# One-hot scatter sums: distances written by ScalarE, columns 8 bytes apart, 48 matmuls in a row

### Which function is being tuned?

```python
inv = jax.lax.rsqrt(jnp.mean(x * x, axis=-1, keepdims=True) + EPS)
x_norm = x * inv * norm_w
q = (x_norm @ wq).reshape(B, T, HEADS, 2, DIM_KEY)
sim = jnp.einsum('bthpd,hkpd->pbthk', q, keys)
s1, i1 = jax.lax.top_k(sim[0], K)
s2, i2 = jax.lax.top_k(sim[1], K)
all_idx = (i1[..., :, None] * NUM_KEYS + i2[..., None, :]).reshape(B, T, HEADS, K * K)
all_scores = (s1[..., :, None] + s2[..., None, :]).reshape(B, T, HEADS, K * K)
final_scores, pk = jax.lax.top_k(all_scores, K)
final_idx = jnp.take_along_axis(all_idx, pk, axis=-1)
hidden = jnp.einsum('btd,bthkd->bthk', x_norm, expert_down[final_idx])
hidden = jax.nn.gelu(hidden, approximate=False) * jax.nn.relu(final_scores)
out = jnp.einsum('bthk,bthkd->btd', hidden, expert_up[final_idx])
```

### What was edited?

ACT no longer copies the places: for each of a step's 16 tokens it writes the row of numbers 0 to 127 minus the token's low place, with one activation whose bias is a column, and DVE compares the 128x2048 result with the constant 0. The tiles of the high part and of its products are laid out in sets of 4 tokens, so that the 32 columns that a matmul reads lie 4 elements (8 bytes) apart and not 16 elements (32 bytes). PE runs all 48 matmuls of a step before `outputs`.

```diff
-            spread(i, k, range(0, SUB // 2))
+            spread(i, k, range(SUB))
             if i > 0:
                 outputs(i - 1, k)
-            spread(i, k, range(SUB // 2, SUB))
...
-                x = e.matmul(banks[:, B_G + n, t * NC:(t + 1) * NC], m.lo[n][:, t, :], m.hw[n][:, part, :, t],
+                x = e.matmul(banks[:, B_G + n, t * NC:(t + 1) * NC], m.lo[n][:, t, :],
+                             m.hw[n][:, part].rearrange("p (g c t) -> p g c t", c=NC, t=SET)[:, t // SET, :, t % SET],
                              start=(part == 0), stop=(part == 2))
...
-        if step > 0:
+        if step == 0:
+            e.wait_ge(s["iotax_ready"], 1)
+        else:
             e.wait_ge(s["lo_made"], step)
-        e.copy(m.placed, bcast(m.turn[i % 2][:, 1, k * SUB:(k + 1) * SUB], "p (t o) -> p t o", [P, SUB, P], o=1)
-               ).then_inc(s["lo_places"], 1)
+        for t in range(SUB):
+            x = e.activation(m.offs[:, t, :], m.iota_lo, ACT.Identity, bias=m.lo_off[i % 2][:, k * SUB + t:k * SUB + t + 1])
+        x.then_inc(s["lo_places"], 1)
...
-        e.copy(m.wpart[i % 2][:, 0, :], banks[:, B_TR, 0:P])
-        e.copy(m.turn[i % 2].rearrange("p a n -> p (a n)"), banks[:, B_TR, P:3 * P]).then_inc(s["turn_copied"], 1)
+        e.copy(m.wpart[i % 2][:, :, 0, :], banks[:, B_TR, 0:P].rearrange("p (k t) -> p k t", t=SUB))
+        e.copy(m.hi_place[i % 2], banks[:, B_TR, P:2 * P])
+        e.mul(m.lo_off[i % 2], banks[:, B_TR, 2 * P:3 * P], -1.0).then_inc(s["turn_copied"], 1)
...
-        e.tensor_tensor(m.hi[n], m.iota_hi, bcast(m.turn[i % 2][:, 0, cols], "p (o t) -> p o t", [P, NC, SUB], o=1),
+        e.tensor_tensor(m.hi[n].rearrange("p g (c t) -> p g c t", t=SET),
+                        bcast(m.iota_hi, "p (o c t) -> p o c t", [P, SUB // SET, NC, SET], o=1, t=SET),
+                        bcast(m.hi_place[i % 2][:, cols], "p (g o t) -> p g o t", [P, SUB // SET, NC, SET], o=1, t=SET),
                         ALU.is_equal).then_inc(*own.up())
         e.wait_ge(s["lo_places"], step + 1)
-        e.tensor_tensor(m.lo[n], m.placed, bcast(m.iota_lo, "p (o a) -> p o a", [P, SUB, P], o=1), ALU.is_equal
-                        ).then_inc(s["lo_made"], 1)
+        e.tensor_scalar(m.lo[n], m.offs, 0.0, None, ALU.is_equal).then_inc(s["lo_made"], 1)
         e.wait_ge(own.sem, own.n)
-        e.tensor_tensor(m.hw[n], bcast(m.hi[n], "p (o a) t -> p o a t", [P, 3, NC, SUB], o=1),
-                        bcast(m.wpart[i % 2][:, :, cols], "p m (o t) -> p m o t", [P, 3, NC, SUB], o=1), ALU.mult
+        e.tensor_tensor(m.hw[n].rearrange("p m (g c t) -> p m g c t", c=NC, t=SET),
+                        bcast(m.hi[n].rearrange("p g n -> p (g n)"), "p (o n) -> p o n", [P, 3, NC * SUB], o=1),
+                        bcast(m.wpart[i % 2][:, k], "p m (g o t) -> p m g o t", [P, 3, SUB // SET, NC, SET], o=1, t=SET), ALU.mult
                         ).then_inc(s["hot_ready"], 1)
```

More of the change, by code:

```diff
@@ L34 @@
 NG = TOK // 512
-NC, G2, SUB = PE_N // P, 2 * P, 16
+NC, G2, SUB, SET = PE_N // P, 2 * P, 16, 4
 GROUPS = TOK // G2
@@ L196, in memory @@
     m.xnT = carve(KD, TOK)
-    m.placed = carve(P * SUB // 2).bitcast(BF16).rearrange("p (t a) -> p t a", t=SUB)
-    m.iota_hi = m.iotag[:, :, :].rearrange("p j e -> p (j e)")[:, 0:NC * SUB // 2].bitcast(BF16).rearrange("p (a t) -> p a t", t=SUB)
+    m.offs = carve(P * SUB // 2).bitcast(BF16).rearrange("p (t a) -> p t a", t=SUB)
+    m.iota_hi = m.iotag[:, :, :].rearrange("p j e -> p (j e)")[:, 0:NC * SET // 2].bitcast(BF16)
     m.iota_lo = m.iotap[:, 0:P // 2].bitcast(BF16)
@@ L204, in memory @@
         m.lo.append(attf[:, o:o + 1024].bitcast(BF16).rearrange("p (t a) -> p t a", t=SUB))
-        m.hi.append(attf[:, o + 1024:o + 1280].bitcast(BF16).rearrange("p (a t) -> p a t", t=SUB))
-        m.hw.append(attf[:, o + 1280:o + 2048].bitcast(BF16).rearrange("p (m a t) -> p m a t", m=3, t=SUB))
+        m.hi.append(attf[:, o + 1024:o + 1280].bitcast(BF16).rearrange("p (g n) -> p g n", g=SUB // SET))
+        m.hw.append(attf[:, o + 1280:o + 2048].bitcast(BF16).rearrange("p (m n) -> p m n", m=3))
     m.sims, m.rest = [m.ht[0][:, :], m.tokens4[:, :]], m.ht[1][:, :]
@@ L228, in memory @@
     m.bh = lk[:, 2176:2304]
-    m.turn = [m.xg[0][:, n * P:(n + 1) * P].bitcast(BF16).rearrange("p (a n) -> p a n", a=2) for n in range(2)]
-    m.wpart = [m.xg[1 + n][:, 0:P * 3 // 2].bitcast(BF16).rearrange("p (a n) -> p a n", a=3) for n in range(2)]
+    m.hi_place = [m.xg[0][:, n * P // 2:(n + 1) * P // 2].bitcast(BF16) for n in range(2)]
+    m.lo_off = [m.xg[0][:, P:2 * P], m.iotag[:, :, :].rearrange("p j e -> p (j e)")[:, P:2 * P]]
+    m.wpart = [m.xg[1 + n][:, 0:P * 3 // 2].bitcast(BF16).rearrange("p (k m t) -> p k m t", m=3, t=SUB) for n in range(2)]
     m.wres = s0[:, 768:1024].rearrange("p (a n) -> p a n", a=2)
@@ L1371, in iotax_pool @@
     e.wait_ge(s["y1_done"], GT)
-    e.iota(m.iota_hi, [[1, NC], [0, SUB]], base=0, channel_multiplier=0, allow_small_or_imprecise_dtypes=True)
+    e.iota(m.iota_hi, [[1, NC], [0, SET]], base=0, channel_multiplier=0, allow_small_or_imprecise_dtypes=True)
     e.iota(m.iota_lo, [[1, P]], base=0, channel_multiplier=0, allow_small_or_imprecise_dtypes=True).then_inc(s["iotax_ready"], 1)
@@ L1522, in rest_parts_dve @@
     wpart = m.wpart[i % 2]
+    by_step = lambda a: a.rearrange("p (k t) -> p k t", t=SUB)
     e.wait_ge(s["turn_copied"], i + 1)
-    e.tensor_tensor(m.wres[:, 0, :], m.banks[:, B_TR, 0:P], wpart[:, 0, :], ALU.subtract).then_inc(s["rest_taken"], 1)
+    e.tensor_tensor(by_step(m.wres[:, 0, :]), by_step(m.banks[:, B_TR, 0:P]), wpart[:, :, 0, :], ALU.subtract).then_inc(s["rest_taken"], 1)
     yield
     e.wait_ge(s["rest_taken"], i + 1)
-    e.tensor_copy(wpart[:, 1, :], m.wres[:, 0, :]).then_inc(*own.up())
+    e.tensor_copy(wpart[:, :, 1, :], by_step(m.wres[:, 0, :])).then_inc(*own.up())
     made = own.n
@@ L1530, in rest_parts_dve @@
     e.wait_ge(own.sem, made)
-    e.tensor_tensor(m.wres[:, 1, :], m.wres[:, 0, :], wpart[:, 1, :], ALU.subtract).then_inc(*own.up())
+    e.tensor_tensor(by_step(m.wres[:, 1, :]), by_step(m.wres[:, 0, :]), wpart[:, :, 1, :], ALU.subtract).then_inc(*own.up())
     made = own.n
@@ L1534, in rest_parts_dve @@
     e.wait_ge(own.sem, made)
-    e.tensor_copy(wpart[:, 2, :], m.wres[:, 1, :]).then_inc(s["kept"], 1)
+    e.tensor_copy(wpart[:, :, 2, :], by_step(m.wres[:, 1, :])).then_inc(s["kept"], 1)
 def advance(work, n):
```

### Where does the old version spend its time?

The page is one execution under the profiler, slowest core; times in us unless marked ns, Lnnn a source line. Parts: engine busy times, 40 slices in busy tenths (PEclk is TensorE's granted clock), DMA queues, the critical chain, the costliest instruction groups (busy, mean ns, idle before and its releaser), DMA issues.

```text
span 1944.3 us, 41256 instructions
## 1 busy us (share of the span) xinstructions
PE 1734.6 (89%) x15248; PEld 1538.6 (79%) x15248; DVE 1284.6 (66%) x5267; ACT 649.6 (33%) x1562; POOL 140.6 (7%) x167
## 2 busy tenths in 40 slices
PE   7876779999963999998458999999999999999999
PEld 3444569999953999998247888888889888888988
DVE  5994521111125232332599999999999999999973
ACT  4884123332331111111333333333333333333331
POOL 0000011111051111110500000000000000000000
PEclk9996579999965999999767999999999999999989
DMA  6000355555455677775520000000000000000000
GB/s 213 12 1 12 100 181 187 197 179 180 168 177 188 196 246 253 256 258 183 183 80 1 2 4 4 5 2 4 4 5 4 4 1 4 4 4 4 5 4 6
DMA packets 91004, 171.33 MB, mean 88 GB/s; under 512 B 7989, under 2 KB 43701, under 8 KB 90422
## 3 DMA queue, kind: packets, MB, share of 16 engines
q1 hardware_dynamic: 83990, 150.07, 23.0%
q0 software_dynamic: 6816, 18.62, 3.2%
HBM read 152.15 MB, written 16.52 MB: 87 GB/s over the span
## 4 chain that ended last, share of the span: by engine, by line
PE 47%; DVE 38%; issue 2%; DMA 2%; POOL 1%; ACT 1%; DVEq 0%; POOLq 0%
PE banks L1140 11%; PE banks L888 7%; PE banks L872 7%; PE banks L1593 5%; DVE att L1681 5%; PE banks L1558 4%; DVE att L1684 4%; PE banks L1165 3%; DVE hs L1426 3%; PE banks L1573 3%; DVE weights L1692 3%; DVE hs L1421 2%; DVE hs L1413 2%; DVE ybias L1471 2%; DVE weights L1467 2%
## 5 line engine op out<-in xcount | busy, mean ns | idle before, releaser
L1593 PEld LDWEIGHTS banks<-att 128*128 128x128 bf16 x6144 | 387.5, 116 | 46.3 <-issue 17.9
L1593 PE MATMUL banks<-att 128*128 128x32 bf16 x6144 | 407.6, 239 | 9.7 <-DVE att L1684 9.6
L1637 ACT COPY weights<-xg 128x2048 bf16<-128x2048 bf16 x128 | 242.8, 1897 | 376.9 <-DVE att L1681 376.9
L1573 PE MATMUL banks<-weights 128*128 128x128 f32 x2048 | 268.7, 288 | 0.8 <-ACT weights L1307 0.8
L1558 PE MATMUL banks<-weights 128*128 128x256 f32 x1024 | 260.5, 401 | 9.3 <-DVE weights L1692 9.3
L1573 PEld LDWEIGHTS banks<-weights 128*128 128x128 f32 x2048 | 252.2, 201 | 1.2 <-issue 1.2
L1558 PEld LDWEIGHTS banks<-weights 128*128 128x128 f32 x1024 | 193.6, 199 | 33.5 <-DVE weights L1692 11.1
L1681 DVE TENSOR_TENSOR att<-weights,iotap 128x2048 bf16<-128x2048 bf16 x128 | 156.3, 1221 | 1.0 <-ACT weights L1637 1.0
L940 ACT ACTIVATE ht<-banks,bcol 128x128 f32<-128x128 f32 x312 | 88.9, 368 | 186.1 <-PE banks L888 186.0
L888 PEld LDWEIGHTS banks<-tokens,weights 128*128 128x128 f32 x1248 | 147.8, 195 | 3.7 <-DVE tokens L907 1.0
L888 PE MATMUL banks<-tokens,weights 128*128 128x128 f32 x1248 | 148.3, 278 | 1.1 <-DVE tokens L907 0.6
(11 more groups left out here) (243 smaller groups left out, 2229.1 us busy)
## 6 DMA issues: line engine op xcount, KB each, us to landing
weights<-in_w1T SPq DMA_DIRECT2D x39, 1024.0 KB, 5.0
weights<-in_W SPq DMA_DIRECT2D x39, 1024.0 KB, 6.5
weights<-in_W SPq DMA_DIRECT2D x47, 512.0 KB, 3.9
rows_out<-ys SPq DMA_DIRECT2D x78, 128.0 KB, 1.7
weights<-in_w2T SPq DMA_DIRECT2D x8, 1024.0 KB, 11.2
weights<-in_downT SPq DMA_DIRECT2D x4, 1024.0 KB, 5.6
weights<-in_up SPq DMA_DIRECT2D x4, 1024.0 KB, 9.4
weights<-in_xT SPq DMA_DIRECT2D x4, 512.0 KB, 4.4
```

Source lines behind the costliest of these rows:

```text
L1573: x = e.matmul(banks[:, b, h * P:(h + 1) * P], m.downT[:, c, (CQ * q + h) * P:(CQ * q + h + 1) * P], m.xnT[:, c, i * P:(i + 1) * P], start ...
L1593: x = e.matmul(banks[:, B_G + n, t * NC:(t + 1) * NC], m.lo[n][:, t, :], m.hw[n][:, part, :, t], start=(part == 0), stop=(part == 2))
L1637: e.copy(m.placed, bcast(m.turn[i % 2][:, 1, k * SUB:(k + 1) * SUB], "p (t o) -> p t o", [P, SUB, P], o=1)).then_inc(s["lo_places"], 1)
```

### How long did it take before?

| what | value |
|---|---|
| median of three runs | 1939.61 us |
| profiled execution, its own time | 1945.54 us |
| its span | 1944.3 us |
| PE, DVE, ACT busy over the span | 89%, 66%, 33% |
| 1400 to 1700 us: PE, DVE, ACT busy of 300 us | 293.88, 296.99, 110.83 us |
| the same stretch, granted TensorE clock | 0.98 |
| 1891 to 1928 us (last steps): PE, DVE, ACT busy of 37 us | 36.22, 19.95, 9.55 us |
| one group of 8 steps, by the chain (1485.61 to 1543.39 us) | 57.8 us |
| DVE comparison of low places (L1681) | 128 x 1222 ns |
| ACT copy of places (L1637) | 128 x 1897 ns |
| ACT gelu (L1628) | 128 x 595 ns |

### What was expected?

The prediction took DVE and PE to share the limit, with DVE setting the end after the change. Its sum was 1939.6 - 56 (comparison) + 6 (ACT at the start and in the last steps) = 1890 us, range 1870 to 1920.

### Faster or slower?

New time over old: 0.986, so faster.

The changed kernel takes 1913.76 us (median of 4 runs, 1910.9 to 1916.14), 27 us less than the 1941.11 us of the kernel before on the same chips: ratio 0.986, 95% interval 0.9839 to 0.9881. That is clear of the noise, but less than the 2% from which this document calls a kernel faster and not the same. The profiled execution took 1910.9 us, its span is 1909.6 us.

What follows compares the result with a forecast made beforehand.

Steps and rivals of the forecast that it cites:

- Both engines must give way: From about 1050 to 1868 us DVE (296.99 of 300 us busy) and PE (293.88) share the limit; a gain needs both quicker.
- The 60 ns of a matmul are the price of columns 32 bytes apart: PE's scatter: 60 ns is the stride's price; at 8 bytes, 48 matmuls save 1 us or more, PE about 6 us a step.
- The unbroken order saves nothing: PE's scatter: running all 48 matmuls in a row saves nothing by itself, as the halves already follow without a gap.
- The comparison falls by 0.32 to 0.53 us, 0.5 taken: DVE's comparison, 1.22 us, falls to 0.90 or 0.69 us; 0.5 taken over 112 steps, 56 us saved.
- The products in sets of 4 cost the same: The products, laid out in sets of 4, should cost the same as before.
- ACT's 4.8 us with gelu hide in a step of 6.7 us: ACT's 16 activations take about 4.2 us instead of 1.9, with gelu 4.8 of a 6.7 us step: hidden.
- +3 us at the start: At the start, where two places come in a row, ACT's longer work shows: +3 us.
- +3 us in the last steps: In the last 8 steps PE needs 4.7 us or less and ACT nearly 5: +3 us.
- The strongest way to the other side: PE gets less clock; single-buffered ACT delays the comparison 0.5 us or more each step: about 1950 us; slower given 0.09.

### Why was the prediction right, and where it missed?

The forecast was 1890 us in a range of 1870 to 1920; the time is 1913.76 us, inside the range and 6 us from its slow end. The direction held, and so did the account of what VectorE and TensorE would do. The size did not: 27 us (1.4%) came where about 50 were forecast. The forecast gave 0.85 to a faster kernel and 0.06 to one that stays the same; with the line between them at 2%, the outcome that it thought unlikely is the one that came. That the time still lies in the range is in part luck: the sum has no term for the loss in the middle groups, and the range is not worked out from one.

**Main cause of the outcome.** Before, VectorE (DVE, 297 of 300 us busy) and TensorE (PE, 294) limited a group of 8 steps together, at 57.8 us. The change relieves both. DVE's comparison went from 1.222 to 0.686 us, and the 48 matmuls of a step from 2.88 to 1.53 us. That would have made the group 57.78 - 8 x 0.536 = 53.5 us. It became 55.9, because in one step of each group DVE waits 2.3 us for ScalarE (ACT): ACT now needs 4.8 us for its 16 activations, has one buffer to write to, and DVE has only 2.6 us of other work there. With ACT writing into a tile of which there are two, and nothing else changed, the kernel took 1868.41 us and a group in the middle 53.5 us. So the wait for a single buffer was worth 45 us, more than the change itself brought.

Point by point:

- *Both engines must give way.* Right. With ACT's copy and the old comparison put back, and only the part on TensorE kept (columns 8 bytes apart, 48 matmuls in a row), the groups in the middle stayed at 57.8 us, and the kernel took 1918.94 us, most of its gain at the start and in the last steps. With the columns 32 bytes apart again and all else of the change kept, it took 1948.25 us against 1944.21 for the kernel before measured beside it, with TensorE busy all the time: 55.3 us of work a group at full clock, by the chain, and 57.0 or 58.7 with the one or two stretches at half clock that a group had.
- *The 60 ns of a matmul are the price of columns 32 bytes apart.* Right: at 8 bytes 32 ns (48 in 1.53 us), back at 32 bytes 60 ns (48 in 2.88 us), from the same tile. It saved 1.35 us a step where 1 us or more was forecast, and TensorE was busy 6.1 us a step (260 of 300 us), where about 6 was forecast. The forecast took this from a row of 39 adjacent columns at 39 ns each. The Trainium skill, "SBUF — State Buffer", section "Door 1: The DMA port swizzle", says that reads which stay at least twice in a 16-byte line go at full speed; 8 bytes apart is two to a line. The runs agree in that 8 bytes is the quicker; whether it is as quick as adjacent columns, no run here shows.
- *The unbroken order saves nothing.* Right as far as it was tried: with the two halves of 24 put back the kernel took 1913.35 us. TensorE had idle time in both, so this does not show the order's worth where TensorE is full.
- *The comparison falls by 0.32 to 0.53 us, 0.5 taken.* Right at the upper end: it fell by 0.54 us, 4.3 us in 8 steps, and the group that two buffers allow is 4.3 us shorter than before. The slope of a larger operation with a constant gave 0.90 us for it and was too dear; half the slope of the two-tensor form gave 0.69. The Trainium skill, "VectorE: DVE Perf Modes", section "The perf-mode tier table (the rule you actually need)", has 693 ns for `tensor_scalar` and 1224 ns for `tensor_tensor` at 2048 bf16 elements; the trace has 686 and 1222.
- *The products in sets of 4 cost the same.* Right: 950 ns, 955 before.
- *ACT's 4.8 us with gelu hide in a step of 6.7 us.* This is the step that failed. The price was low (16 activations forecast at 4.2 us, 4.8 measured, starting 0.29 us apart and not 0.26; 5.4 us with gelu). The larger error was to compare ACT's work with the mean step. DVE's steps are uneven, as the selections are dealt out to them by quota: the time between one comparison and the next is 8.6 us in the longest step (1487.32 to 1495.89 us in the chain of the changed kernel) and would be 3.2 us in the shortest, as the run with two buffers shows. A single buffer hands nothing over from a long step to a short one. By the run with two buffers it cost 36.4 us over the 15 groups, 2.4 us in each of the last 13 and 4.9 us in the first, where the forecast had 3 us at the start and nothing for the rest.
- *+3 us at the start.* About right: the first group is 4.2 us longer than before.
- *+3 us in the last steps.* It came to 0.1 us (69.0 us behind the last transpose, 68.9 before), and that is luck, as two larger terms cancel. TensorE's quicker matmuls alone were worth 15.6 us (53.3 us with the old copy and comparison put back), and ACT took all of it back: a step there is 4.8 us of activations and 0.7 us of comparison in turn. Even with two buffers ACT sets that step, at 4.67 us where TensorE needs 3.35, and 61.5 us remain. The forecast had seen ACT but counted neither the gain that it would eat nor the comparison in the loop.
- *The strongest way to the other side* (less clock for TensorE, ACT late by 0.5 us in each step, 1950 us). ACT was late, but in one step of eight. The clock did fall, to 0.93 from 0.98 on average, and it cost nothing that the end saw: DVE did not wait for TensorE between 1100 and 1840 us.

The Trainium skill, "ScalarE: Activation LUTs", section "What ACT_TABLE_LOAD costs", gives 280 ns + 0.833 ns an element for an activation with its bias from a column, and an overlap of about 93 ns between neighbours. By these I estimate 387 ns at 128 elements and 4.79 us for 16. The trace agrees: 387 ns each, starts 293 ns apart, and 4.79 us for 16.

### What carries over to other kernels?

Where a producer writes one buffer, add its time to the time in which the consumer reads it (here 4.8 and 0.7 us) and compare the sum with the shortest interval between two uses (3.2 us), not with the mean; uneven work on the consumer turns into waits, and a second buffer, here one that already existed, was worth 45 us. Where two engines are both full, a change to one showed almost only at the edges; look for what must fall on each. And let a matmul's moving columns lie close: 32 columns took 60 ns at 32 bytes and 32 ns at 8.

### What did the runs show of the hardware?

A comparison in place, the 2048 bf16 elements of a tile overwritten by their result, costs the same as from one tile to another: 683 ns against 686 ns.

In the changed kernel TensorE's granted clock fell after its own waits, while the other engines were busy. PE stood still from 1462.9 to 1466.1 us, waiting for DVE to multiply the hidden values by the weights; these are the stages around it, and the granted clock is the number after the last bracket:

```profile
1461.00:1463.00 2.00, 1.88 (x52) 1.75 (x50) 2.00 (x21) 2.00 (x9) 0.00 (x0) 1.00 0.00 0
1463.00:1466.00 3.00, 0.00 (x0) 0.00 (x0) 3.00 (x27) 2.29 (x8) 0.00 (x0) 0.78 0.00 0
1466.00:1470.00 4.00, 3.89 (x10) 3.17 (x11) 4.00 (x22) 2.91 (x10) 0.00 (x0) 0.50 0.01 2
1470.00:1474.00 4.00, 4.00 (x65) 3.99 (x65) 4.00 (x20) 3.07 (x11) 0.00 (x0) 0.81 0.10 33
```

At the lower level (0.50, 1.2 GHz) 8 output matmuls took 3.78 us, at the higher (1.00, 2.4 GHz) 1.97 us. It cost nothing here, as VectorE set the pace.

The clock also fell where the trace shows no wait of TensorE at all. With the columns 32 bytes apart again and all else of the change kept, PE was busy 300 of 300 us, and yet from 1200 to 1920 us there were 22 stretches at half clock. These are the stages around one:

```profile
1462.00:1465.60 3.60, 3.60 (x56) 3.59 (x56) 1.94 (x5) 2.80 (x9) 0.00 (x0) 1.00 0.00 0
1465.60:1469.00 3.40, 3.40 (x10) 2.69 (x10) 1.93 (x4) 2.46 (x9) 0.00 (x0) 0.50 0.00 0
```

Before it fell, PE ran 48 of the scatter's matmuls, as in every step; what made it fall is open. There it was not free: each stretch added 1.65 us, and a group with one took 57.0 us, a group with two 58.7, where the chain at full clock adds up to 55.3.
